# Router gate as eight extra columns of the key product and of the output projection, the first norm folded into centred weights and a scale, PSUM banks and engine order laid out anew

**Profiler page.** The page is one execution under the profiler, slowest core; times in us unless marked ns, Lnnn a source line. Parts: engine busy times, 40 slices in busy tenths (PEclk is TensorE's granted clock), DMA queues, the critical chain, the costliest instruction groups (busy, mean ns, idle before and its releaser), DMA issues.

```text
span 213.3 us, 5300 instructions
## 1 busy us (share of the span) xinstructions
PE 191.0 (90%) x1812; PEld 151.7 (71%) x1817; DVE 125.5 (59%) x463; ACT 112.9 (53%) x233; POOL 89.1 (42%) x131
## 2 busy tenths in 40 slices
PE   7899999898999999999999998999999877988700
PEld 4346858867897896896887887887767757988600
DVE  0064176597688458448629728558676974877600
ACT  2173766529826736736645663540575635887200
POOL 8116500080281172153154046033017777777770
PEclk9999999999999999999999999999999996999975
DMA  4999991598122620810011001002613547665210
GB/s 145 380 346 339 264 348 54 184 309 255 44 78 76 223 76 24 274 53 25 0 41 33 0 25 50 3 0 78 166 33 100 148 157 220 188 182 184 93 53 0
DMA packets 22411, 28.01 MB, mean 131 GB/s; under 512 B 2479, under 2 KB 20215, under 8 KB 22136
## 3 DMA queue, kind: packets, MB, share of 16 engines
q1 hardware_dynamic: 19752, 21.43, 33.2%
q0 software_dynamic: 2640, 6.34, 8.4%
HBM read 20.36 MB, written 8.31 MB: 134 GB/s over the span
## 4 chain that ended last, share of the span: by engine, by line
PE 65%; DVE 12%; ACT 7%; DMA 5%; issue 4%; POOL 2%; SPq 1%; POOLq 1%; DVEq 0%; ACTq 0%
PE ps L837 33%; PE bank L813 6%; PE ps L849 5%; PE bank L830 4%; PE ps L1014 3%; DMA xb<-in_x_dram 3%; ACT xn L401 3%; PE ps L790 3%; PE ps L957 2%; DMA xb<-sorted_rows 2%; PE ps L885 2%; POOL out_dram L382 2%; DVE stats L530 2%; PE ps L1011 2%; PE ps L1029 2%
## 5 line engine op out<-in xcount | busy, mean ns | idle before, releaser
L382 POOL DMA_INDIRECT out_dram<-xb,token x31 | 30.2, 975 | 10.2 <-issue 9.0
L357 POOL DMA_INDIRECT sorted_rows<-row,pos x24 | 25.3, 1053 | 18.1 <-DVE pos L593 10.4
L368 POOL TENSOR_TENSOR hb<-h,bias_bc 128x256 f32<-128x256 f32 x24 | 16.9, 737 | 26.5 <-DVE row L720 21.1
L340 POOL TENSOR_TENSOR seen_part<-seen,onehot 128x8 bf16<-128x8 bf16 x7 | 1.4, 203 | 56.6 <-DVE onehot L584 56.6
L837 PE MATMUL ps<-wexp_hi,xT_hi 128*128 x62 | 20.8, 336 | 2.4 <-DVE xb L779 2.1
L837 PE MATMUL ps<-wqkv_hi,xT_hi 128*128 128x512 f32 x48 | 20.1, 419 | 0.0
L514 ACT ACTIVATE xn<-xb 128x256 f32<-128x256 f32 x31 | 18.4, 594 | 2.8 <-DMA xb<-sorted_rows 2.7
L837 PE MATMUL ps<-wqkv_lo,xT_hi 128*128 128x512 f32 x48 | 18.9, 395 | 0.0
L837 PE MATMUL ps<-wqkv_hi,xT_lo 128*128 128x512 f32 x48 | 18.9, 394 | 0.0
L813 PE MATMUL bank<-xb,filt 128*32 128x256 f32 x280 | 18.0, 386 | 0.4 <-DMA xb<-in_x_dram 0.4
L530 DVE BATCH_NORM_STATS2 stats<-h 128x6 f32<-128x256 f32 x24 | 8.6, 415 | 16.3 <-ACT h L450 14.0
(11 more groups left out here) (153 smaller groups left out, 495.9 us busy)
## 6 DMA issues: line engine op xcount, KB each, us to landing
xb<-in_x_dram SPq DMA_DIRECT2D x16, 640.0 KB, 6.8
xb<-sorted_rows SPq DMA_DIRECT2D x31, 129.5 KB, 2.6
xb<-in_x_dram SPq DMA_DIRECT2D x8, 256.0 KB, 3.8
wexp<-in_wexpT_dram SPq DMA_DIRECT2D x2, 1024.0 KB, 7.5
sorted_rows<-zero_row SPq DMA_DIRECT2D x1, 1036.0 KB, 14.3
xn<-in_wqkvT_dram SPq DMA_DIRECT2D x2, 384.0 KB, 6.7
out_dram<-xb,token POOLq DMA_INDIRECT x31, 2.9
sorted_rows<-row,pos POOLq DMA_INDIRECT x24, 2.9
```

What stands on the lines that cost most here:

```text
L357: pool.indirect_dma_start(sorted_rows, bass.IndirectOffsetOnAxis(ap=pos[a][:, t:t + 1], axis=0), row[a][:, t, :], None, bounds_check=E * R ...
L368: ins = nc.gpsimd.tensor_tensor(hb[n][:, t * C:(t + 1) * C], h[n][:, t * C:(t + 1) * C], bias_bc[:, :], ALU.add)
L382: pool.indirect_dma_start(out_rows, bass.IndirectOffsetOnAxis(ap=token[u][:, 0:1], axis=0), y[u], None, bounds_check=NTOK - 1, oob_is_err= ...
```

**Starting point.**

| | us |
|---|---|
| median of 3 runs (lowest to highest) | 214.04 (213.94 to 214.28) |
| span of the profiled execution | 213.3 |
| PE / PEld busy | 191.0 / 151.7 |
| DVE / ACT / POOL busy | 125.5 / 112.9 / 89.1 |
| first filter product starts (chain) | 8.76 |
| first q, k, v product starts (chain) | 18.65 |
| attention of pair 0 ends, step 1 starts with a filter product (chain) | 29.20 |
| attention of the last pair ends (chain) | 148.10 |
| load of the last 20 tiles' rows starts (chain) | 173.44 |

**Task.**

```python
h = tok(x)                                    # (16, 750, 256) -> (16, 192, 256)
n1 = layernorm(h)
qkv = relu(einsum('bnc,oc->bno', n1, qkv_weight)); q, k, v = split into 32 heads of 8
v_pad = concatenate([v, ones])
vk = einsum('bnhe,bnhd->bhed', v_pad, k)      # 9 x 8 a head
vk_q = einsum('bhed,bnhd->bnhe', vk, q)
p = vk_q[..., :8] / (vk_q[..., 8:] + 1e-15)
h = h + einsum('bnc,oc->bno', p, proj_weight) + proj_bias
n2 = layernorm(h)
chosen = argmax(einsum('bsh,eh->bse', n2, gate_w))          # 8 experts
out = h + n2 + expert_w[chosen] @ n2
```

**Change tried.** The gate's 8 columns are put between the key and the value columns of the input weights, and `proj_weight` times the gate is put as 8 columns behind the projection weights. Both weights are centred first (the column mean over the channels is taken off), so that neither needs the norm's shift; the first norm's 1/std is applied as ACT's `scale` when keys and values leave PSUM. The second norm is no longer computed inside the steps: its scale does not alter an argmax. The product for keys and values (512 columns) becomes two, of 264 and 256 columns. The three projection outputs are written back to back in banks 0 to 2, as are other outputs that one instruction reads.

```diff
-            load(0, 0)
-            for k in range(KC):
-                sp.dma_start(wqkv[k], wqkvT[k * P:(k + 1) * P, :]).then_inc(S["wqkv_loaded"], 16)
+            for k in range(KC):
+                sp.dma_start(wqkg[k][:, :], wqkgT[k * P:(k + 1) * P, :]).then_inc(S["wqkg_loaded"], 16)
+            load(0, 0)
...
-            def norm(dst, src, rstd, shift, ready):
-
-                for t in range(TT):
-                    nc.scalar.activation(dst[:, t, :], src(t), ACT.Identity, bias=shift(t), scale=rstd(t)).then_inc(S[ready], 1)
...
-            def x2T_out(s, a):
-
-                act.wait_ge(S["t2_done"], s - 1)
-                nc.scalar.activation(x2T[a][:, :, :], tr_ps[:, :, 0:TT * P], ACT.Copy).then_inc(S["x2T_ready"], 1)
...
+                    pair = ps[:, (3, None, 6)[t]:(5, None, 8)[t], 0:C].rearrange("p v (g c) -> p v g c", c=GRP)
+                    nc.scalar.activation(kv[a][:, (0, None, 3)[t], :, 0:GRP].rearrange("p (v g) c -> p v g c", v=2), pair, ACT.Relu, scale=scale).then_inc(S["kv_ready"], 1)
...
+            def token_scores(s, a):
+
+                dve.wait_ge(S["gate_out_ready"], 1)
+                for t, (keys, _) in enumerate(kv_banks):
+                    dve.wait_ge(S["kv_ready"], TT * s + t + 1)
+                    nc.vector.tensor_tensor(score_h[a][:, t, :], keys[:, C:PROJ], gate_out[:, KC * E:], ALU.add).then_inc(S["score_h_ready"], 1)
+
+            def residual(p, b, turn):
+
+                dve.wait_ge(S["hb_ready"], p + 1)
...
+                dve.wait_ge(S["proj_done"], p + 1)
+                nc.vector.tensor_tensor(row[b][:, :, 0:C], proj_ps[:, :, 0:C], hb[b][:, :].rearrange("p (t c) -> p t c", c=C), ALU.add).then_inc(S["h2_ready"], 1)
+                dve.wait_ge(S["score_h_ready"], TT * (p + 1))
+                nc.vector.tensor_tensor(score[b][:, :, :], proj_ps[:, :, C:PROJ], score_h[b][:, :, :], ALU.add).then_inc(S["score_ready"], 1)
...
                 if prev:
...
+                    residual(s - 1, n, turn)
+                    if not now:
+                        choose(s - 1, n)
+                        second_stats(s - 1, n)
...
-            def second_norm_flip(s, a):
-
-                flip(lambda m: tr_ps[:, m, :], xn2[a], "xn2_ready", TT * (s - 2)).then_inc(S["t2_done"], 1)
-
-            def scores(s, a):
-
-                pe.wait_ge(S["x2T_ready"], s - 1)
-                for t in range(TT):
-                    for k in range(KC):
-                        ins = nc.tensor.matmul(b6[:, t * E:(t + 1) * E], x2T[a][:, k, t * P:(t + 1) * P], gate[:, k, :],
-                                               start=k == 0, stop=k == KC - 1)
-                ins.then_inc(S["score_done"], 1)
-
-            def keys_values(s, a, t, bank):
-
-                split_product(bank[:, :], [lambda k, x=x: x[:, k, t * P:(t + 1) * P] for x in (xT_hi[a], xT_lo[a])],
-                              [lambda k, w=w: w[:, k, C:] for w in (wqkv_hi, wqkv_lo)]).then_inc(S["kv_done"], 1)
+            def keys_values(s, a, t, keys, values):
+
+                x = [lambda k, x=x: x[:, k, t * P:(t + 1) * P] for x in (xT_hi[a], xT_lo[a])]
+                split_product(keys[:, 0:PROJ], x, [lambda k, w=w: w[:, k, KEYS:VALUES] for w in (wqkg_hi, wqkg_lo)])
+                split_product(values[:, 0:C], x, [lambda k, w=w: w[:, k, VALUES:] for w in (wqkg_hi, wqkg_lo)]).then_inc(S["kv_done"], 1)
...
+            def gate_products():
+
+                pe.wait_ge(S["wprojb_loaded"], 16)
+                pe.wait_ge(S["centred"], KC)
+                for m in range(KC):
+                    for k in range(KC):
+                        nc.tensor.matmul(b7[:, m * E:(m + 1) * E], wprojb_sb[:, k, m * P:(m + 1) * P], wqkg[k][:, GATE:GATE + E], start=k == 0, stop=k == KC - 1)
...
+            def weight_mean():
+
+                pe.wait_ge(S["mean_w_ready"], 1)
+                pe.wait_ge(S["wqkg_loaded"], 16 * KC)
+                for bank, cols in ((b5, slice(0, 512)), (b6, slice(512, WIDE))):
+                    for k in range(KC):
+                        ins = nc.tensor.matmul(bank[:, 0:cols.stop - cols.start], mean_w[:, :], wqkg[k][:, cols], start=k == 0, stop=k == KC - 1)
+                ins.then_inc(S["wqkg_mean"], 1)
```

In the last two steps the fillers (`warm_up`, products whose result is not used) of PE are left out, pair 6 is ranked directly after the transpose of pair 7's attention, and pair 7's three scatters stand on POOL ahead of the first output tile instead of behind it:

```diff
-                if old and not now:
-                    if prev:
-                        second_norm_flip(s, a)
-                        warm_up(4, b7)
-                        scores(s, a)
...
                     attention_flip(s - 1, n)
+                if old and prev and not now:
+
+                    ranks(s, a, rank_late)
...
-                if old and not prev:
-                    tile(0, 0, 0)
...
+                if not prev and old:
+                    tile(0, 0, 0)
+                    tile(1, 1, 0)
```

More of the change, by code:

```diff
@@ L36 @@
 WLEAD = RING - 1
+GATE = 2 * C
+KEYS = C
+VALUES = 2 * C + E
+WIDE = 3 * C + E
+PROJ = C + E
 CONSTS = {}
@@ L202, in run_tiles @@
         def run_tiles(eng, tile):
-            for j in range(1, RING):
+            for j in range(2, RING):
                 tile(j, j % RING, j // RING)
@@ new lines, in keys_values_all, with second_std, attention_hi @@
+            def keys_values_all(s, a):
+                act.wait_ge(S["rstd1_ready"], s + 1)
+                for t in range(TT):
+                    keys_values_out(s, a, t)
+            def second_std(p, b):
+                act.wait_ge(S["var2_ready"], p + 1)
+                nc.scalar.activation(std2[b][:, :], mv2[b][:, :, 1], ACT.Sqrt, bias=eps_t[:, 0:1]).then_inc(S["std2_ready"], 1)
+            def attention_hi(p, b):
+                for m, bank in enumerate((b0, b1)):
+                    act.wait_ge(S["at_done"], KC * p + m + 1)
+                    nc.scalar.activation(attT_hi[b][:, m, :], bank[:, 0:TT * P], ACT.Copy).then_inc(S["attT_hi_ready"], 1)
@@ L435, in step @@
             def step(s, a, turn, now=True, prev=True, nxt=True, old=True):
                 n = 1 - a
+                if isinstance(s, int) and s == -1:
+                    act.wait_ge(S["centred"], KC)
+                    for k in range(KC):
+                        nc.scalar.activation(wqkg_hi[:, k, :], wqkg[k][:, :], ACT.Copy).then_inc(S["wqkg_hi_ready"], 1)
                 if isinstance(s, int) and s == 0:
                     act.wait_ge(S["kv_ones"], 8)
-                if isinstance(s, int) and s == 2:
-                    experts_hi(1, 0)
+                    keys_values_all(s, a)
@@ L445, in step @@
                         act.wait_ge(S["hb_ready"], s)
[L446 to L452, removed]
-                    for k in range(KC):
-                        nc.scalar.activation(wqkv_hi[:, k, :], wqkv[k], ACT.Copy).then_inc(S["wqkv_hi_ready"], 1)
-                if old and now:
-                    x2T_out(s, a)
-                if prev:
[L458 to L462, removed]
-                if old and not now:
-                    if prev:
[L465 to L477, removed]
+                    nc.scalar.activation(h[n][:, :], conv_flat[:, 0:TT * C], ACT.Copy).then_inc(S["h_ready"], 1)
+                if prev:
+                    attention_hi(s - 1, n)
+                if old:
+                    second_std(s - 2, a)
+                if old and prev and not now:
+                    tile(-4, 4, -1)
+                    tile(-3, 5, -1)
+                if now:
+                    if not (isinstance(s, int) and s == 0):
+                        keys_values_all(s, a)
                 if nxt:
@@ L495, in step @@
+                if isinstance(s, int) and s == 2:
+                    experts_hi(1, 0)
+                    experts_hi(1, 1)
                 if nxt:
                     act.wait_ge(S["t1_done"], s + 2)
-                    nc.scalar.activation(xT_hi[n][:, :, :], tr_ps[:, :, 0:TT * P], ACT.Copy).then_inc(S["xT_hi_ready"], 1)
+                    nc.scalar.activation(xT_hi[n][:, :, :], flip_ps, ACT.Copy).then_inc(S["xT_hi_ready"], 1)
                 if isinstance(s, int) and s == 0:
-                    act.wait_ge(S["wproj_loaded"], 32)
@@ L500, in step @@
-                    nc.scalar.activation(wproj_hi[:, :, :], wproj, ACT.Copy).then_inc(S["wproj_hi_ready"], 1)
+                    act.wait_ge(S["wproj_loaded"], 16)
+                    nc.scalar.activation(wproj_hi[:, :, 0:C], wproj, ACT.Copy)
+                    act.wait_ge(S["gate_out_ready"], 1)
+                    nc.scalar.activation(wproj_hi[:, :, C:], gate_out[:, 0:KC * E].rearrange("p (k e) -> p k e", e=E), ACT.Copy).then_inc(S["wproj_hi_ready"], 1)
                     experts_hi(0, 0)
@@ L502, in step @@
                     experts_hi(0, 1)
-                if prev and (nxt or not now):
-                    second_norm(s - 1, n)
+                if prev and not now:
+                    tile(-2, 6, -1)
+                if prev and not now:
+                    tile(-1, 7, -1)
+                if not prev and old:
+                    tile(0, 0, 0)
+                    tile(1, 1, 0)
             def tile(j, u, turn):
```

(168 more changed lines are left out.)

338 lines of the change are left out of this document (124 added, 214 removed).

**Predicted.** PE was taken to bound the kernel up to 148.1 us, then POOL's indirect DMAs. 214.0 - 9.6 (steps) - 0.7 (start) - 3.7 (tail) + 1.5 (waits, clock) = 201.5 us, range 197.5 to 207.5.

**Effect.** The kernel now needs 4.7% less time.

The changed kernel took 204.28 us, median of 4 runs (203.58 to 205.46), against 214.16 us for the kernel before (213.94 to 214.33): a ratio of 0.9526, with a 95% interval of 0.9481 to 0.957. The forecast was 201.5 us, with a range of 197.5 to 207.5.

A forecast was written before the change was run, and what follows sets the result against it.

The forecast's parts named there:

- PE is the limit of the steps, and 1.9 us a step fall away: Steps 2 to 7: second-norm transposes (0.66 us) and scores (1.24 us) leave PE; net of added work, 9.6 us gained.
- DVE's new work: In the steps: DVE gains some 2 us of work a step and has 6 free, so PE stays the limit.
- A product costs by its columns, and weight loads stay hidden: Key and value products: 0.235 us for 512 columns, 0.121 for 256; the split adds about 0.2 us a step.
- The strongest way to a slower kernel: Steps: 18 extra weight loads of 0.188 us don't hide, 27 us over eight pairs, some 227 us; slower given 0.04.
- The start gains 0.7 us: Before the steps: filter pushed back about 2.3 us, norm ahead of the first transpose falls away; 0.7 us gained.
- The tail gains 3.7 us, less 1.5 for waits and the clock: After attention's end: pair 7's scatter at about 13.5 us, then 34 issues; 61.5 us instead of 65.2, 1.5 us set against it.
- new waits and the clock: Allowance of 1.5 us against the gains, for new waits and a clock that may fall without the fillers.

**Why the prediction was right, and where it was not.**

**The main cause.** The kernel fell from 214.16 to 204.28 us because PE, which bounds the steps, lost the transposes of the second norm and the gate's own products, 1.9 us a step in the steps 2 to 7. With the same amount of work given back to PE in the changed kernel, the step grew from 15.17 to 17.08 us and the kernel took 215.69 us: the whole gain was gone. But less work on PE was not enough by itself. With 1.57 us of that work taken out of each step of the kernel before, and nothing else changed, a step lost only 0.7 us and the kernel 2.3 us (212.62 against 214.94). PE now waited 0.75 us a step, 4.5 us in all, for the transposed attention to be read out of banks that it was to write, and 1.6 us more than before for the second norm from ACT. The change takes both waits away, with the new share of PSUM banks and by making no norm there. That the banks are needed was shown: with the wait for the attention put into the changed kernel it took 225.08 us. How much of the gain is theirs was not, since that wait is longer in the new order of DVE than it was in the old one; nor was the norm on ACT tested apart.

**PE is the limit of the steps, and 1.9 us a step fall away: right.** The four full steps without a wait take 15.15 to 15.19 us. Two of them had taken 16.98 and 16.99 us, so 1.8 us less each; 1.6 had been forecast net of what is added, with 0.66 us for transposes that take 0.80 in the middle steps. DVE's new work was put at some 2 us a step; it was busy for 3.9 us more in the whole kernel (129.4 against 125.5). Over the steps 1 to 7 the gain was 13.3 us and not 9.6, since things went away that the forecast had not counted. Step 2, in which PE waited 1.1 us for the second norm from ACT, shrank from 18.76 to 15.18 us. Step 1, from which no work was taken, became 0.9 us shorter, 0.6 of it a wait for ACT. And from step 7 went seven fillers, 1.46 us, with a wait of 0.7 us ahead of them; the step became 2.7 us shorter:

```profile
48.63 1.33 PE L830 MATMUL bank<-consts,xn 128*128 128x128 f32 x6 [1.07 <-ACT xn L401]
```

```profile
132.67 1.46 PE bank L790 x6
```

The first line is from PE's timeline of the kernel before, the second from its chain. One step went the other way: in step 3 PE waited 1.0 us, since DVE was busy for 2.3 us with the low parts of the expert weights, and it took 16.40 us.

**A product costs by its columns, and weight loads stay hidden: right for these products.** The key and value products, now twice as many, take about 4.45 us a step against 4.30 (1.65 and 2.80 us, against 1.41 and 2.89); the projection takes 2.39 against 2.31. Together 0.2 us a step. The strongest way to a slower kernel, 18 loads of 0.188 us each that don't hide, did not come about. The reading by columns has a lower end, and the change gains by it: the 12 score products had only 8 columns and took 1.24 us, 0.103 each, hardly less than one of 256, while 8 more columns in other products cost 0.2 us a step, the split included. The Trainium skill, "TensorE: Matmul & The Clock Gate", section "Back-to-back issue gap", has a formula for isolated products, N/2.4 + 2.5 ns, which gives 216 ns for 512 columns and, as an estimate from it, 109 ns for 256; the trace has 235 ns and 118 to 121 ns, near it and in the same proportion. The same section of the Trainium skill gives about 131 ns for products of 512 columns in a sustained stream of loads and products; the trace doesn't agree.

**The start gains 0.7 us: wrong in sign.** It lost 3.7 us in the profiled execution, and 2.0 to 2.7 in four others with the same start. The forecast counted the norm that falls away and the later filter, and left out two things. The filter of pair 1, 2.3 us of PE's time, was ahead of the first products, in time that PE had free; now it stands behind them. And DVE made the low parts of the input weights only at 14.45 us, after a wait of 3.0 us for a load that they don't need. With both orders put back, step 1 began at 30.3 us and not at 31.2 to 31.9, but the next load of x held it up, and the kernel took 203.25 us, which the noise doesn't set apart from 204.28.

**The tail gains 3.7 us, less 1.5 for waits and the clock: mis-sized.** It gained 0.1. Pair 6's scatter came 8.1 us after the attention's products and not 4, which cost nothing, as pair 7's came later still. Pair 7's first scatter, behind which POOL issues at a fixed pace, came 16.6 us after the attention's products and not 13.5. About 2 us of that was the clock: the fillers were left out, PE was idle for 5.4 of 6.5 us, and the last projection ran at a granted clock of 0.50, 4.34 us against 2.39. With fillers put back the kernel took 201.79 us. Some 1 us more was DVE's order, which put the choice for pair 6 ahead of the low parts that the projection waits for; with that order alone changed that scatter came 1.0 us earlier and the kernel took 202.95 us. Both, new waits and the clock, were named in the forecast, and given 1.5 us where they cost about 3; another 0.6 us is a wait of POOL among the outputs.

So the total lay in the range partly by luck: 3.7 us too little for the steps stand against 4.4 us too much for the start and 2.1 for the tail.

**What to carry to other kernels.**

An engine that is busy in every microsecond isn't proof that removed work comes out in full: the work may stand in a gap that a buffer or bank would otherwise force. Look at what the next instruction on that engine waits for, and when that was released, before counting removed work as time. And where a step is made shorter at a place where its engine already idles, see what the granted clock does to the work behind the pause: 24 fillers, whose results nothing uses, gained 1.8 us by the trace here.

**What the runs showed of the hardware.**

- Weight loads of 128 x 128 in float32r stay hidden behind products of 256 columns that follow each other every 0.118 us, though each product has its own load. By their rows the loads last 0.188 us each, so they overlap one another as well. The Trainium skill, "TensorE: Matmul & The Clock Gate", section "The mechanism", says in its list of what overlaps that a weight load overlaps with running products only when the row group differs; here all use all 128 rows, the trace doesn't agree, and the measurement decides. It fits another sentence of that section of the Trainium skill, by which a load for the background weight buffer is also pulled ahead.
- Of the float32 products with a load of 128 x 128 each, those of 8 columns stood 0.103 us apart (12 took 1.24 us), hardly less than the 0.118 us of those with 256. No run shows what sets that distance.
- The granted clock fell behind a pause in PE's work, and stayed low when the work came back: after 138.5 us PE was busy 0.85 of 3.5 us at 1.00, then 0.27 of 3.0 us at 0.68 on average, and the next 4.4 us ran at 0.50 although PE was busy in all of them. With fillers in the same place it stayed at 1.00 through the projection. The Trainium skill, "TensorE: Matmul & The Clock Gate", section "What's actually happening", has the two levels of 2.4 and 1.2 GHz, and the trace agrees: 18 equal products took 2.39 us at the one and 4.34 us at the other.
- A pause in the middle steps could lower the clock too. In the changed kernel with the old wait put in, 36 products behind pauses of 1.8, 4.1 and 2.2 us took 6.65 to 6.80 us, against 4.99 without them, and the stretches of 16 us around them had 0.89 to 0.91 granted on average. Behind a later pause of 2.3 us the clock was 1.00; what decides it no run shows.
